# Attention on fp32r halves, sums kept as features by tokens, and dense products before the first half unit

## The chip, the cores and the metric

The kernel runs on one core of a Trainium2 chip. The metric is the device time of one execution in microseconds (us). The core has five engines with a queue each: TensorE (PE; its weight loads are shown apart as PEld), VectorE (DVE), ScalarE (ACT), GpSimd (POOL) and SyncE (SP), which here issues nearly all the transfers. Each engine works through its own program in order and waits on semaphores that the others raise.

## What is computed

A macaron block of two layers on x of 4 x 1024 tokens x 128 features: token mixing, attention, token mixing, then a mixture of experts, a linear recurrence and a mixture of experts again. Only the attention is touched by the change:

```python
q = (x @ w_q).reshape(B, S, N_HEAD, HEAD_DIM).transpose(0, 2, 1, 3)     # 16 heads of 8
k = (x @ w_k).reshape(B, S, N_KV_HEAD, HEAD_DIM).transpose(0, 2, 1, 3)  # 4 of 8
v = (x @ w_v).reshape(B, S, N_KV_HEAD, HEAD_DIM).transpose(0, 2, 1, 3)
q = _apply_rope(q)
k = _apply_rope(k)
k = jnp.repeat(k, N_GROUP, axis=1)
v = jnp.repeat(v, N_GROUP, axis=1)
scores = jnp.einsum('bhqd,bhkd->bhqk', q, k) * scale
attn = jax.nn.softmax(scores, axis=-1)
out = jnp.einsum('bhqk,bhkd->bhqd', attn, v)
out = out.transpose(0, 2, 1, 3).reshape(B, S, D_MODEL)
return out @ w_o
```

with S = 1024 and x the layer-normed input; the result is added to the input.

## The kernel before, in words

The program is a row of stages. Each is a block in which every engine has its own program, and the next block begins when all engines are through. Three stages matter here.

**Project** (`project_stage`). Eight chunks of 512 tokens are normed, turned, multiplied by the weights of queries, keys and values, and rotated. To get the precision of f32 from bf16 products, queries and keys are split into three bf16 parts (`PARTS = 3`): ScalarE copies the rotated values to bf16, VectorE subtracts (`rest`), ScalarE copies the rest, GpSimd subtracts again. SyncE stores the parts to DRAM and loads them back, each repeated three times, so that one product over 9 x 8 = 72 rows forms all nine cross terms.

**Attend** (`attention_stage`). There are U = 16 units: a batch element and a key head, with its G = 4 query heads. Each unit has two halves of 512 queries. Two kinds of score products are made. The first pass (`pass1`, tiles `attend_s`) puts 128 queries on the output partitions and 1024 keys along the row, as two products of 512 columns; VectorE takes the maximum of each row (`take_maximum`, L822), 16 tiles a half unit, in two buffers. The second (`scores`, L746, `attend_st`) puts 128 keys on partitions and 512 queries along the row, with two more rows of 74 that carry minus the maxima; ScalarE takes the exponential from PSUM (L896), and `values` (L756) multiplies by v, with the sums of the four heads in four groups of 32 output columns, and a column of ones in v that gives the denominator. A half unit has KT = 8 key tiles of 128 keys. The first pass runs one unit ahead of the second, in the same loop: in each key tile TensorE issues, in this order, two score products, the sums of the key tile before, two more score products, two tiles of the first pass (four products). Unit 0's first pass is done alone before the loop: 32 tiles, called the prologue here. The last unit has no first pass beside it.

The maxima of a half unit are turned by TensorE into 16 rows (`turn_maxima`), negated and split into two bf16 parts by VectorE (`split_maxima`, L839 and L841), and put by SyncE into rows 72 and 73 of the query operand (`put_maxima`). The sums of a half unit are copied out of PSUM by VectorE (L848, once per half unit), turned by TensorE in four pieces into tokens by features (`turn_sums`), inverted (L854) and scaled (L857) into the tile `attended`.

**Attended out** (`attention_out_stage`). ScalarE gathers four units' values per chunk, TensorE turns them, ScalarE copies, TensorE multiplies by w_o, VectorE adds to x and takes the statistics for the next norm; the factors of that norm end the stage.

The order of all this is written out by hand. SyncE works through one list: per unit six transfers for the first pass of two units ahead (`load1`), six for the second pass (`load2`), the maxima, and three that fill regions for the mixture of experts.

## Time and profile before

| | us |
|---|---|
| median of 3 runs | 1608.8 (1608.57 to 1609.71) |
| the profiled execution | 1609.15, span 1607.3 |
| PE busy | 1406.7 (88%) |
| DVE busy | 1115.1 (69%) |
| ACT busy | 909.8 (57%) |
| POOL busy | 341.4 (21%) |
| row maxima (L822), 512 instructions | 603.1, mean 1220 ns |
| exponentials (L896), 992 of 1024 | 538.4, mean 594 ns |

### The profile page before, as it was taken

The numbers are of one execution on the slowest core, as the hardware profiler recorded it, in microseconds if no ns is written. First come the engines' busy times: TensorE is split into PE (matmuls) and PEld (weight loads), VectorE is DVE, ScalarE is ACT, GpSimd is POOL, SyncE is SP. The second block draws the span as 40 slices with busy tenths as digits, with TensorE's granted clock in tenths as the row PEclk, the third lists the DMA queues.
The fourth block names the chain that finished last, engine by engine and source line by source line (L and its number), as shares of the span: only waits on it lengthen the run. The fifth ranks groups of instructions, "written<-read, shape, count | busy, mean of one in ns | idle before, by whom it ended". The sixth has DMA issues, their size and how long they took to land. (4 is left out here: it accounts for less than half of the span.)

```text
span 1607.3 us, 29663 instructions
## 1 busy us (share of the span) xinstructions
PE 1406.7 (88%) x8144; PEld 747.1 (46%) x8145; DVE 1115.1 (69%) x2102; ACT 909.8 (57%) x1999; POOL 341.4 (21%) x343
## 2 busy tenths in 40 slices
PE   4778999999999999999999776969997379879991
PEld 3431233333333333333332454649997255579991
DVE  4879788888888888888885366655554576635552
ACT  5340677777777777777778773425443443334450
POOL 2250000000000000000000022754444206734444
PEclk9895999999999999999999987979999679989996
DMA  6623222121122212122200000112221301122215
GB/s 229 261 72 93 72 83 83 39 80 60 67 82 82 82 37 79 60 70 82 82 19 2 0 1 14 52 56 63 60 59 32 105 1 46 52 63 61 60 50 160
DMA packets 72180, 110.43 MB, mean 69 GB/s; under 512 B 14738, under 2 KB 54936, under 8 KB 69424
## 3 DMA queue, kind: packets, MB, share of 16 engines
q1 hardware_dynamic: 63408, 92.66, 17.8%
q0 software_dynamic: 8704, 16.93, 3.2%
q8 instruction: 34, 0.56, 0.1%
q14 instruction: 34, 0.28, 0.1%
HBM read 51.59 MB, written 58.73 MB: 69 GB/s over the span
## 5 line engine op out<-in xcount | busy, mean ns | idle before, releaser
L822 DVE TENSOR_REDUCE attend_maxima<-attend_s 128x1 f32<-128x1024 f32 x512 | 603.1, 1220 | 100.1 <-PE attend_s L730 99.2
L896 ACT ACTIVATE attend_weights<-attend_st 128x512 f32<-128x512 f32 x992 | 538.4, 594 | 227.7 <-PE attend_st L746 227.7
L746 PE MATMUL attend_st<-mix_q,mix_k 74*128 74x512 bf16 x992 | 309.8, 387 | 0.3 <-ACT attend_weights L896 0.3
L730 PE MATMUL attend_s<-mix_k,mix_q 72*128 72x512 bf16 x1024 | 281.5, 396 | 12.8 <-SPq L63 7.9
L756 PE MATMUL attend_pv<-attend_weights,attend_v 128*32 128x512 f32 x2048 | 274.5, 608 | 0.6 <-ACT attend_weights L896 0.6
L746 PEld LDWEIGHTS attend_st<-mix_q,mix_k 74*128 74x128 bf16 x992 | 77.5, 97 | 311.1 <-ACT attend_weights L896 280.1
L1502 POOL DMA_INDIRECT results<-moe_y,moe_index x144 | 141.4, 982 | 187.3 <-DVE moe_y L1279 179.2
L730 PEld LDWEIGHTS attend_s<-mix_k,mix_q 72*128 72x128 bf16 x1024 | 98.1, 99 | 154.6 <-DVE attend_maxima L822 31.7
L1262 DVE TENSOR_TENSOR moe_hidden<-moe_silu,moe_up 128x352 f32<-128x352 f32 x144 | 75.1, 521 | 125.2 <-ACT moe_silu L1468 121.0
L711 POOL COPY attend_v<-mix_values 128x256 f32 (+1 forms) x16 | 6.4, 400 | 699.7 <-PE attend_pv L756 697.5
L1468 ACT ACTIVATE moe_silu<-moe_gate 128x352 f32<-128x352 f32 x144 | 66.8, 464 | 148.9 <-PE moe_up L1373 148.9
L1396 PE MATMUL moe_down<-w_down,moe_ht 128*128 (+1 forms) x864 | 121.0, 276 | 0.1
L1396 PEld LDWEIGHTS moe_down<-w_down,moe_ht 128*128 128x128 f32 (+1 forms) x864 | 107.7, 191 | 1.2 <-issue 0.5
L1494 POOL DMA_INDIRECT regions<-recur_moe_rows,recur_moe_slot x64 | 61.4, 959 | 85.0 <-DVE recur_moe_slot L1189 65.7
L1494 POOL DMA_INDIRECT regions<-mix_moe_rows,mix_moe_slot x64 | 62.6, 978 | 57.8 <-DVE mix_moe_slot L1189 38.6
L1384 PE MATMUL moe_ht<-ident,moe_hidden 128*128 128x128 f32 (+1 forms) x432 | 71.2, 273 | 3.1 <-issue 2.6
L756 PEld LDWEIGHTS attend_pv<-attend_weights,attend_v 128*32 128x32 f32 x2048 | 40.4, 108 | 68.6 <-issue 67.1
L1269 DVE TENSOR_TENSOR moe_xt_lower<-moe_turn,moe_xt_upper 128x128 fp32r<-128x128 f32 x144 | 42.0, 292 | 41.7 <-ACT moe_xt_upper L1480 35.5
L1369 PE MATMUL moe_gate<-mix_upper_gate,moe_xt_upper 128*128 x144 | 59.7, 415 | 0.8 <-DVE moe_xt_lower L1269 0.4
L1429 ACT ACTIVATE moe_sh_silu<-moe_gate 128x512 f32<-128x512 f32 (+1 forms) x48 | 28.6, 596 | 56.2 <-PE moe_up L1314 56.2
L1390 PE MATMUL moe_turn<-ident,moe_rows 128*128 128x128 f32 x144 | 40.3, 280 | 20.6 <-DMA moe_rows<-regions 19.0
L1474 ACT ACTIVATE moe_ht<-moe_ht 128x256 f32<-128x256 f32 x144 | 54.5, 379 | 5.7 <-PE moe_ht L1384 5.3
(220 smaller groups left out, 1919.4 us busy)
## 6 DMA issues: line engine op xcount, KB each, us to landing
regions<-filler SPq DMA_DIRECT2D x58, 585.0 KB, 4.7
mix_q<-query_parts SPq DMA_DIRECT2D x96, 192.0 KB
moe_rows<-regions SPq DMA_DIRECT2D x144, 65.0 KB, 1.8
...
```

Of the source, the lines that this page charges most:

```text
L730: last = pe.matmul(s1_ps[m % 2][:, j * CH:(j + 1) * CH], q1[n % 2][:, half, r, t * P:(t + 1) * P], k1[n % 2][:, j * CH:(j + 1) * CH], star ...
L746: pe.matmul(bank, k2[n % 2][:, kt * P:(kt + 1) * P], q2[n % 2][:, half, r, :], start=True, stop=True).then_inc(s["st_full"], 1)
L756: last = pe.matmul(pv_ps[r * 32:(r + 1) * 32, :], v2[n % 2][:, kt, :], weights[kt % 2][:, r, :], start=(kt == 0), stop=(kt == KT - 1))
L822: dve.reduce_max(maxima[n % 2][:, half, m % G, m // G:m // G + 1], s1_ps[m % 2][:, :], AX.X)\
L896: act.activation(weights[kt % 2][:, r, :], score_bank(i, n, m * 4 + r)[0], ACT.Exp, scale=SCALE)\
L1262: dve.tensor_tensor(hidden[j % 2][:, :], silu[j % 2][:, :], up_ps[j % 2][:, 0:F], ALU.mult)\
L1369: pe.matmul(out[j % 2][:, 0:F], xt_upper[j][:, :], upper, start=True, stop=False)
L1384: last = pe.transpose(ex_ht_ps[0:width, h, :], hidden[(j - 1) % 2][:, first:first + width], k.ident[:, :])
L1396: last = pe.matmul(down_ps[j % 2][:, 0:D], ht[j % 2][0:width, h, :], w["down"][0:width, ds(e, 1), h, :].rearrange("p a f -> p (a f)"), sta ...
L1468: act.activation(silu[j % 2][:, :], gate_ps[j % 2][:, 0:F], ACT.Silu).then_inc(x["ex_silu_done"], 1)
L1494: pool.indirect_dma_start(slots[:, :], bass.IndirectOffsetOnAxis(m["slot"][c][:, n:n + 1], 0), m["rows"][c][:, n, :], None).then_inc(scatt ...
L1502: pool.indirect_dma_start(results[:, :], bass.IndirectOffsetOnAxis(index[j][:, :], 0), y[j][:, :], None, bounds_check=B * T * CHOICES - 1, ...
```

## The change

- Queries and keys are split into two fp32r parts in place of three bf16 parts. The contraction has 2 x 2 x 8 = 32 rows and two for the maxima, 34 in all, and each operand is held twice, on partitions 0 to 33 and on 64 to 97 (`SIDE`). The first pass uses one side for each half of the keys; the second pass uses the lower side for heads 0 and 1 and the upper side for heads 2 and 3, in turn. The two parts are f32 in memory, and the second remainder and its operations are gone from the project stage.
- The two rows of ones in `k2`, and rows of zeros for the first pass, come by transfers at the start of the project stage in place of two memsets of GpSimd. Buffers of the project stage lie in the tile `attended`.
- The maxima are negated and split before they are turned; ScalarE copies the turned maxima out of PSUM. They share the bank of the sums. The score products have three banks instead of two.
- The sums are copied by ScalarE and sent to DRAM as features by tokens (four transfers a half unit). They are loaded back as 128 features x 512 tokens, with the denominators of all heads apart; VectorE inverts these, TensorE spreads them over the features with a table of ones (`widen`), VectorE multiplies, and TensorE multiplies by w_o. Six of the eight chunks do this within the last unit, one step per key tile; the other two are left to the stage `attended out`.
- Between the prologue and the first half unit TensorE makes 12 f32 products of the identity with itself, 128 x 128, into a bank that the next product overwrites (`warm`).

```diff
-PARTS = 3
+PARTS = 2
 SPLIT = PARTS * PARTS * HD
 AUG = SPLIT + 2
+SIDE = 64
+PAIRS = G // 2
+ROWS = SIDE + AUG
 VW = 32
...
+    def load1(self, sp, u, j):
 
         unit_q, unit_k = self.qd[ds(u, 1), :, :, :, :, :], self.kd[ds(u, 1), :, :, :]
-        for a in range(PARTS):
-            rows = slice(a * HD * PARTS, (a + 1) * HD * PARTS)
-            sp.dma_start(kk[rows, :], unit_k.rearrange("u d i t -> (u d i) t")).then_inc(sem, 16)
-
-            sp.dma_start(q[rows, :, :, :], unit_q[:, :, a, :, :, :].rearrange("u d (b h) r t -> (u d) b (h r t)", b=1)
-                         .to_broadcast([HD, PARTS, G * T])).then_inc(sem, 16)
+        for side in range(2):
+            for a in range(PARTS):
+                rows = slice(side * SIDE + a * HD * PARTS, side * SIDE + (a + 1) * HD * PARTS)
+                sp.dma_start(self.k1[j][rows, :].bitcast(F32),
+                             unit_k[:, :, :, side * CH:(side + 1) * CH].rearrange("u d i t -> (u d i) t"))\
+                  .then_inc(self.q1_in[j], 16)
+                sp.dma_start(self.q1[j][rows, :, :, :].bitcast(F32),
+                             unit_q[:, :, a, :, :, :].rearrange("u d (b h) r t -> (u d) b (h r t)", b=1)
+                             .to_broadcast([HD, PARTS, G * T])).then_inc(self.q1_in[j], 16)
...
+            pair = slice(side * PAIRS, (side + 1) * PAIRS)
+            for a in range(PARTS):
+                rows = slice(side * SIDE + a * HD * PARTS, side * SIDE + (a + 1) * HD * PARTS)
+                sp.dma_start(self.k2[j][rows, :].bitcast(F32), unit_k.rearrange("u d i t -> (u d i) t"))\
+                  .then_inc(self.q2_in[j], 16)
+                for half in range(2):
+                    sp.dma_start(self.q2[j][rows, half, :, :].bitcast(F32),
+                                 unit_q[:, :, a, half:half + 1, pair, :].rearrange("u d h r t -> (u d) h (r t)")
+                                 .to_broadcast([HD, PARTS, PAIRS * CH])).then_inc(self.q2_in[j], 16)
...
-                    pool.wait_ge(s["q_split2"], n)
-                    pool.tensor_tensor(parts[:, 2, :], rest[c][:, :], parts[:, 1, :], ALU.subtract)\
-                        .then_inc(s["q_split3"], 1)
+                    pool.wait_ge(s["q_split1"], n)
+                    pool.tensor_tensor(parts[:, 1, :].bitcast(F32R), rot[c][:, :], parts[:, 0, :], ALU.subtract)\
+                        .then_inc(s["q_split2"], 1)
...
-                    dve.tensor_tensor(rest[c][:, :], rot[c][:, :], q_parts[(n - 1) % QB][:, 0, :], ALU.subtract)\
-                       .then_inc(s["q_rest"], 1)
...
+    def send(self, sp, o_sb, u, half, sent):
+        for g in range(G):
+            sp.dma_start(self.sums[ds(u, 1), g, :, half * CH:(half + 1) * CH].rearrange("u r t -> (u r) t"),
+                         o_sb[g * 32:g * 32 + HD + 1, :]).then_inc(sent, 16)
+
+    def load(self, sp, n, loaded):
+        sums = self.sums[n // 2 * HKV:(n // 2 + 1) * HKV, :, :, n % 2 * CH:(n % 2 + 1) * CH]
+        sp.dma_start(self.rows[:, n, :], sums[:, :, 0:HD, :].rearrange("u g d t -> (u g) d t")).then_inc(loaded, 16)
+        sp.dma_start(self.dens[n // 4][n % 4 * 32:n % 4 * 32 + H, :],
...
+    def invert(self, dve, tile, rows):
+        return dve.reciprocal(self.recip[tile][rows, :], self.dens[tile][rows, :])
+
+    def widen(self, pe, n, wide):
+        rows = slice(n % 4 * 32, n % 4 * 32 + H)
+        return pe.matmul(wide, self.spread[rows, :], self.recip[n // 4][rows, :], start=True, stop=True)
+
+    def normalize(self, dve, n, wide):
+        return dve.tensor_tensor(self.cols[n % 2], self.rows[:, n, :], wide, ALU.mult)
+
+    def project(self, pe, w, n, out):
+        for j in range(TC):
+            last = pe.matmul(out[:, j * P:(j + 1) * P], self.cols[n % 2][:, j * P:(j + 1) * P], w["o"][:, :],
+                             start=True, stop=True)
+        return last
...
+        def place(r):
+
+            return slice(r % 2 * SIDE, r % 2 * SIDE + AUG), r // 2
+
+        def head(r):
+
+            return r % 2 * PAIRS + r // 2
...
+            def half_unit(i, n, half, before):
                 u = unit(i, n)
-                if exists(i, n + 2):
+                if half == 0 and not exists(i, n + 1):
+                    sp.wait_ge(s["dens_set"], nth(2))
+                    for j in range(2):
+                        sp.wait_ge(o_out[j], nth(SENT * HKV * attended.EARLY // 2))
+                    for c in range(attended.EARLY):
+                        attended.load(sp, c, rows_in)
+                if half == 1 and exists(i, n + 2):
 
                     sp.wait_ge(s["s1_full"], nth(u * 32 + 32))
                     units.load1(sp, u + 2, n % 2)
-                if exists(i, n + 1):
+                if half == 0 and exists(i, n + 1):
 
                     after(sp, s["pv_done"], u * 16)
                     units.load2(sp, u + 1, (n + 1) % 2)
-                put_maxima(i, n, 1)
-                if exists(i, n + 2):
+                if before:
+                    bn, bhalf = before
+                    sp.wait_ge(s["o_copied"], nth(unit(i, bn) * 2 + bhalf + 1))
+                    attended.send(sp, o_sb[bhalf], unit(i, bn), bhalf, o_out[bhalf])
+                if exists(*following(i, n, half)[:2]):
+                    put_maxima(*following(i, n, half))
...
+            def fill(n, half, m, into):
+
+                t, r = m // G, m % G
+                for side in range(2):
+                    rows = slice(side * SIDE, side * SIDE + AUG)
+                    last = pe.matmul(into[:, side * CH:(side + 1) * CH],
+                                     q1[n % 2][rows, half, head(r), t * P:(t + 1) * P],
+                                     k1[n % 2][rows, :], start=True, stop=True)
+                last.then_inc(s["s1_full"], 1)
...
+            def warm(out, count):
+
+                for _ in range(count):
+                    pe.matmul(out, k.ident[:, :], k.ident[:, :], start=True, stop=True)
...
+                pe.wait_ge(s["m_split"], nth(h + 1))
+                after(pe, s["m_copied"], h)
+                after(pe, s["o_copied"], h - 1)
...
+                rows, g = place(r)
+                back = (1, 0, 2)[m] if m < BANKS else BANKS - m - 1
+
+                after(pe, s["exp_done"], unit(i, n) * 64 + half * 32 - back)
+                pe.matmul(st_ps[m % BANKS][:, :], k2[n % 2][rows, kt * P:(kt + 1) * P],
+                          q2[n % 2][rows, half, g, :], start=True, stop=True).then_inc(s["st_full"], 1)
...
+                if kt == 0 and exists(*following(i, n, half)[:2]):
+
+                    pe.wait_ge(s["m_copied"], nth(u * 2 + half + 2))
+                elif kt == 0:
+                    pe.wait_ge(s["o_copied"], nth(u * 2 + half))
...
+            def between(i, n, half, kt, tile):
+
+                step = half * KT + kt
+                if exists(i, n + 1):
+                    pass1(i, n + 1, half, 2 * kt + tile)
+                elif tile == 1 and 1 <= step <= 2 * attended.EARLY:
+                    if step % 2:
+                        widen(step // 2)
+                    else:
+                        project(step // 2 - 1)
...
                     scores(i, n, half, kt, 0)
+                    between(i, n, half, kt, 0)
                     scores(i, n, half, kt, 1)
-                    all_first = not more and (half or kt)
-                    if all_first:
-                        scores(i, n, half, kt, 2)
-                        scores(i, n, half, kt, 3)
+                    scores(i, n, half, kt, 2)
...
+            warm(st_ps[0][:, :P], 12)
...
+                h = unit(i, n) * 2 + half
+                dve.wait_ge(s["s1_max"], nth((h + 1) * TILES))
+                after(dve, s["m_turned"], h)
+                found = maxima[:, half, :, :, :].rearrange("p a g t -> p (a g t)")
+                dve.tensor_scalar(minus[:, 0, :].bitcast(F32R), found, -1.0, None, ALU.mult).then_inc(s["m_upper"], 1)
+                dve.wait_ge(s["m_upper"], nth(h + 1))
+                dve.scalar_tensor_tensor(minus[:, 1, :].bitcast(F32R), found, -1.0, minus[:, 0, :],
                                          ALU.mult, ALU.subtract).then_inc(s["m_split"], 1)
...
+            attended.invert(dve, 0, slice(0, P)).then_inc(s["inverted"], 1)
+            attended.invert(dve, 1, slice(0, 64)).then_inc(s["inverted"], 1)
...
+            def copy_sums(i, n, half):
+
+                u = unit(i, n)
+                act.wait_ge(s["pv_done"], nth((u * 2 + half + 1) * KT))
+                after(act, o_out[half], u * SENT)
+                act.activation(o_sb[half][:, :], pv_ps[:, :], ACT.Copy).then_inc(s["o_copied"], 1)
+
+            def copy_maxima(i, n, half):
+
+                u = unit(i, n)
+                act.wait_ge(s["m_turned"], nth(u * 2 + half + 1))
+                if half:
+                    act.wait_ge(m_in[0], nth((u + 1) * MIN))
+                else:
+                    after(act, m_in[1], u * MIN)
+                act.activation(minus_m[:, :], maxima_ps, ACT.Copy).then_inc(s["m_copied"], 1)
...
+                        if kt == 1 and r == 0 and exists(*following(i, n, half)[:2]):
+                            copy_maxima(*following(i, n, half))
+                    if kt == 0 and before:
+                        copy_sums(i, *before)
```

On TensorE, around the second key tile of a half unit, before (`attend_s` is the first pass, `attend_st` the scores, `attend_pv` the sums, `attend_small` the turned maxima):

```order
L746 MATMUL attend_st<-mix_q,mix_k 128x512 x2
L730 MATMUL attend_s<-mix_k,mix_q 128x512 x4
L738 MATMUL attend_small<-ident,attend_maxima 16x128
L746 MATMUL attend_st<-mix_q,mix_k 128x512 x2
L756 MATMUL attend_pv<-attend_weights,attend_v 32x512 x4
```

And after the change, in the same place, to the middle of the third key tile:

```order
L809 MATMUL attend_s<-mix_k,mix_q 128x512 x2
L830 MATMUL attend_pv<-ident,attend_minus 32x128
L839 MATMUL attend_st<-mix_q,mix_k 128x512
L851 MATMUL attend_pv<-attend_weights,attend_v 32x512 x4
L839 MATMUL attend_st<-mix_q,mix_k 128x512
L809 MATMUL attend_s<-mix_k,mix_q 128x512 x2
L839 MATMUL attend_st<-mix_q,mix_k 128x512 x2
```

The first pass stands between the first and the second score, and between the third and the fourth; the sums come last in a key tile. The maxima are turned ahead of the fourth score and of the sums of key tile 0.

On TensorE in the last unit after the change (`mix_q_parts` and `mix_k_parts` hold the inverted denominators, the normed features and the table of ones there):

```order
L839 MATMUL attend_st<-mix_q,mix_k 128x512 x3
L650 MATMUL attend_s<-mix_q_parts,mix_k_parts 128x512
L830 MATMUL attend_pv<-ident,attend_minus 32x128
L839 MATMUL attend_st<-mix_q,mix_k 128x512
L851 MATMUL attend_pv<-attend_weights,attend_v 32x512 x4
L839 MATMUL attend_st<-mix_q,mix_k 128x512 x3
L657 MATMUL attend_s<-w_o,mix_q_parts 128x128 x4
```

Where the last unit had only scores and sums, a product of the output's projection now stands in each of 12 key tiles, between the third and the fourth score.

## Rows read from the trace of the kernel before

**Rows 1.** Windows: length, then busy time (instructions) by engine, granted clock, DMA share, GB/s.
```profile
119.00:157.00 38.00, 32.88 (x66) 4.34 (x64) 37.87 (x34) 0.64 (x2) 0.00 (x0) 0.50 0.30 90
172.00:860.00 688.00, 688.00 (x3892) 217.05 (x3891) 593.82 (x616) 508.28 (x938) 5.60 (x14) 1.00 0.20 66
```
**Rows 2.** Timeline of PE, one key tile: start us, length us, what, records.
```profile
854.38 0.65 PE L746 MATMUL attend_st<-mix_q,mix_k 74*128 74x512 bf16 x2
854.96 1.06 PE L756 MATMUL attend_pv<-attend_weights,attend_v 128*32 128x512 f32 x8
855.96 0.60 PE L746 MATMUL attend_st<-mix_q,mix_k 74*128 74x512 bf16 x2
856.40 1.03 PE L730 MATMUL attend_s<-mix_k,mix_q 72*128 72x512 bf16 x4
857.27 0.65 PE L746 MATMUL attend_st<-mix_q,mix_k 74*128 74x512 bf16 x2
```
**Rows 3.** Timeline of DVE in the attention stage.
```profile
119.09 28.25 DVE L822 TENSOR_REDUCE attend_maxima<-attend_s 128x1 f32<-128x1024 f32 x24 [2.24 <-PE attend_s L730]
147.26 0.27 DVE L839 TENSOR_SCALAR attend_minus_m<-attend_small 16x128 bf16<-16x128 f32 x1
...
185.98 0.68 DVE L848 COPY attend_o_sb<-attend_pv 128x512 f32<-128x512 f32 x1
...
857.04 2.35 DVE L822 TENSOR_REDUCE attend_maxima<-attend_s 128x1 f32<-128x1024 f32 x2 [0.53 <-PE attend_s L730]
...
867.96 0.68 DVE L848 COPY attend_o_sb<-attend_pv 128x512 f32<-128x512 f32 x1
...
901.35 0.69 DVE L848 COPY attend_o_sb<-attend_pv 128x512 f32<-128x512 f32 x1 [12.77 <-PE attend_pv L756]
```
**Rows 4.** Timeline of PE in the experts: fp32r products of 352 columns.
```profile
1150.10 0.33 PE L1370 MATMUL moe_gate<-w_gate,moe_xt_upper 128*128 x1
1150.26 0.32 PE L1369 MATMUL moe_up<-mix_upper_up,moe_xt_upper 128*128 x1
```
**Rows 5.** Timeline of PE in the second token mix: f32 products.
```profile
936.87 1.02 PE L308 MATMUL mix_key<-mix_xk,w_mix_k 128*128 128x512 f32 x2
937.73 1.05 PE L312 MATMUL mix_gate<-w_mix_r,mix_xr 128*128 128x128 f32 x8
```
**Rows 6.** Timeline of ACT in the last unit.
```profile
878.93 1.09 ACT L896 ACTIVATE attend_weights<-attend_s 128x512 f32<-128x512 f32 x2
879.92 1.09 ACT L896 ACTIVATE attend_weights<-attend_st 128x512 f32<-128x512 f32 x2
```
**Rows 7.** Timeline of DVE, end of the project stage.
```profile
116.16 0.69 DVE L549 TENSOR_TENSOR mix_k_parts<-project_k_rest,mix_k_parts 128x512 bf16<-128x512 f32 x1 [0.69 <-ACT mix_k_parts L602]
```
**Rows 8.** Timeline of SP's queue: issues of transfers.
```profile
107.04 0.79 SPq L406 DMA_DIRECT2D mix_q<-query_parts  x1
...
125.28 7.74 SPq L413 DMA_DIRECT2D query_parts<-mix_q_parts  x12
```
**Rows 9.** Timeline of PE, f32 products at the lower clock.
```profile
934.67 1.91 PE L312 MATMUL mix_gate<-w_mix_r,mix_xr 128*128 128x128 f32 x8
936.38 0.65 PE L229 MATMUL mix_turn<-ident,mix_xn 128*128 128x128 f32 x4
```
**Rows 10.** Timeline of PE: the first score products after the prologue.
```profile
155.69 1.06 PE L746 MATMUL attend_st<-mix_q,mix_k 74*128 74x512 bf16 x2
```
**Rows 11.** Windows at the start of the loop, columns as in rows 1.
```profile
162.00:168.50 6.50, 6.50 (x22) 1.52 (x19) 2.36 (x2) 2.17 (x4) 0.00 (x0) 0.50 0.45 134
168.50:175.00 6.50, 6.50 (x37) 2.18 (x36) 4.71 (x4) 4.94 (x10) 0.00 (x0) 1.00 0.01 3
```
**Rows 12.** Line 114's instructions: duration ns min/median/max, first and last start, forms.
```profile
L114 DVE RECIPROCAL rstd<-root x9: 178/352/354, 14.8 to 1306.9; 128x32 f32<-128x32 f32 x5, 128x8 f32<-128x8 f32 x4
```
**Rows 13.** Timeline of DVE, end of the stage attended out.
```profile
922.43 0.19 DVE L115 SCALAR_TENSOR_TENSOR shift<-mean,rstd 128x32 f32<-128x32 f32 x1
```
**Rows 14.** A window in the second token mix, columns as in rows 1.
```profile
946.00:951.00 5.00, 4.56 (x35) 3.81 (x34) 4.93 (x11) 4.97 (x12) 2.33 (x2) 1.00 0.00 2
```

389 lines of the change are left out of this document (175 added, 214 removed).

## The prediction

> **What bounds the kernel now.** I read the engine shares by window first, then the timelines of the engines inside one step, then the granted clock. From 172 to 860 us, the part in which a unit's attention runs beside the maxima of the next one, TensorE is busy for all 688 us at full clock, VectorE for 593.8 and ScalarE for 508.3 [rows 1]. So TensorE sets the pace there. One key tile of 128 keys repeats with a step of 2.89 us (854.38 to 857.27) [rows 2]: 0.58 for two score products up to the start of the weighted sums, 1.00 for the eight records of the sums, 0.44 for two more score products, 0.87 for the four products of the maxima. The last two give 0.216 us for one product of 512 columns. Eight of them are 1.73, so the sums with the changeover before and after them take 2.89 - 1.73 = 1.16. VectorE stands still 0.53 us a key tile, waiting for TensorE; its two maxima start 1.175 apart where nothing interrupts them (24 in 28.25 us) [rows 3]. The sums are copied out once per half unit: copy 1 of 32 starts at 185.98, copy 30 at 867.96 [rows 3], 29 half units of 23.52 us. That period times about 30 is what the change works on.
>
> **The pairs of products (the large term).** Three bf16 thirds become two fp32r halves, so a score product contracts 34 rows, and its operands stand on partitions 0 to 33 or 64 to 97. The numbers of products stay: 4 scores and 4 maxima products a key tile. What they cost hangs on two things. First, an fp32r product: with 352 columns two of them start 0.16 apart [rows 4], where 352 columns at the bf16 pace would be 0.216 x 352/512 = 0.149; I add the difference and take 0.229 for 512 columns. Second, whether a product on the lower partitions runs beside one on the upper. No row shows that for partitions. The nearest is the sums: eight records of 512 columns, each with 32 output columns, take 1.00 us, while two records of an f32 product with 128 output columns take 0.86 (936.87 to 937.73) [rows 5]; four products with separate output columns thus cost about as much as one. So separate parts of the array do run at once in this kernel, and I take it that separate row halves do. The order of a key tile is then score | maxima pair | score pair | maxima pair | score | sums: five slots in place of eight. 5 x 0.229 + 1.16 = 2.30 us of TensorE a key tile (8 x 0.229 + 1.16 = 2.99 if nothing pairs).
>
> The Trainium skill, TensorEngine Tiling (Array Packing), Overview, promises up to twice the speed for a contraction of at most 64 rows; TensorE: Matmul & The Clock Gate, Part 3, What overlaps and what doesn't, says weight loads go under running products only where the row group differs, which would put loads in the open here. Every bf16 product has its own load on the same rows as the one before, and they still start 0.216 apart [rows 2], so this trace contradicts the second rule for bf16; what it would give for fp32r is the first rival below.
>
> **What is late next.** VectorE: 2 x 1.175 = 2.35 us a key tile, 18.8 a half unit. Its copy of the sums (0.68), the reciprocal (0.25) and the scaling leave it; negating and splitting the maxima stays, 0.6 us (147.26 to the next maximum) [rows 3], now between two half units. ScalarE takes 0.98 to 0.99 for two exponentials (878.93 to 879.92) [rows 6], 15.8 a half unit, plus a copy of the sums at 0.6 and one of the maxima at 0.3: 16.7, below VectorE. The tightest chain on TensorE: a maximum ends, the pair that waited for its bank (0.23), a score (0.23), the sums with changeovers (1.16), a score (0.23), the next pair to its end (duration about 0.4): 2.25, and it may take 2.35. So VectorE should have no gap in an ordinary key tile, with 0.1 to spare. At the start of a half unit it will: ScalarE copies the sums of the last half unit after its first four exponentials (they come at about 2.0 us), the transpose of the maxima waits for that copy and a third score behind it, ScalarE copies the transposed maxima (ready at about 3.6), and the sums of key tile 0 wait for this copy, since they share a bank. TensorE then reaches the pair for maximum 4 at about 5.3, it is filled at 5.7, and VectorE wanted it at 5.3: 0.4, and perhaps 0.1 to 0.3 after it. Half unit: 18.8 + 0.6 + 0.4 + 0.4 (what the 0.1 of slack doesn't hold) = 20.2. The floor is 19.4 (VectorE alone); the upper end of this case is 21. 29 x (20.2 - 23.52) = -96.3 us.
>
> **The project stage.** It drops the second remainder: a VectorE subtraction and a ScalarE copy per chunk, and of the keys' chain one subtraction and one copy. TensorE paces the chunks, so only the end counts. The stage ends with the last subtraction for the keys at 116.16 [rows 7], and the removed copy and subtraction ahead of it take 1.5 + 0.7 with waits; -2.5 us. The load of the first unit doubles its queries (about 1.05 MB against 0.59) in eight transfers; a query load keeps SyncE 0.79 us [rows 8]. It starts earlier by the same shortening, so I cost it at nothing, and at +3 if it lands after the barrier. Bounds for the part: -4 to +3.
>
> **Prologue and dense products.** The 32 maxima of unit 0 run at 1.175 either way, with TensorE at half clock (0.50 granted from 119 to 157) [rows 1]. Then come 12 f32 products of 128 x 128 that nothing reads, 24 records. At half clock eight such records take 1.71 us (934.67 to 936.38) [rows 9]: 24 x 0.213 = 5.1 us on TensorE, and nothing hides them except the last two maxima, which no score waits for. Before, the first half unit took from its first score at 155.69 [rows 10] to copy 1 at 185.98 [rows 3], 30.3, that is 6.8 more than 23.5; the clock was at half until 168.5 under full load and rose then [rows 11]. If the dense products bring the rise forward by their own length, the first half unit pays 5.1 + about 3.5 of low clock + 20.2 = 29: -1 us. Bounds: +5 (they warm nothing) to -4.
>
> **The last unit.** It has no next maxima, and gets the output projection of six chunks in 12 of its 16 key tiles: a f32 product of 512 columns (0.86) [rows 5] or 4 of 128 (eight records: half of 1.71 [rows 9], 0.86). TensorE a key tile: score pair 0.23, score 0.23, the extra 0.86 with a changeover 0.09, score 0.23, sums 1.16 = 2.80, above ScalarE's 1.97. 12 x 2.80 + 4 x 1.97 = 41.5. VectorE must invert the sums first: its reciprocal takes 0.178 for 8 and 0.352 for 32 elements a partition [rows 12], 7.25 ns each, so 3.8 us for 512, twice in a row ahead of the first product; TensorE waits in order, some 1.5 and then 2 us: +3.6. In all 45 against 33.4 (copy 30 to copy 32 at 901.35) [rows 3]: +11.7, bounds +4 to +15.
>
> **The end of attention.** Before: from 901.35 to the shift at 922.43 [rows 13], 21.1 us for 8 chunks. After: 2 chunks, but in a chain: copy 0.6, four sends at 0.64 on SyncE (12 in 7.74) [rows 8] and some 2 to land, barrier 1, four loads 4.7, a reciprocal 3.8, the product at low clock 2.1, 0.7, projection 1.9, two adds with sums 3.2, the factors 2.0: 24.6. +3.5, bounds -3 to +8. Removing the gather, the turns and six chunks is thus eaten by the round trip. SyncE has 39 transfers a unit instead of 19, at 0.6 about 24 of 40 us, with the maxima's four needed 16 us after they are ready: hidden.
>
> **Sum.** -96.3 - 2.5 - 1 + 11.7 + 3.5 = -84.6 against this execution's 1609.15 us (span 1607.3, 1.85 around it) = 1524.6; the median of the runs is 0.35 below it: 1524.
>
> **Rivals.** *Weight loads in the open.* Two loads must go in one slot of 0.229, and a f32 record of 128 x 128 with its load costs 0.11 (half of 1.71 for eight) [rows 9], so pairs need 0.22: no reserve. If a load shows in each of the five slots, a key tile is 2.30 + 5 x 0.11 = 2.85, the half unit 23.2, and the sum about 1611; if in the three pairs alone, 2.63 and 21.5 and 1562. For it: no reserve. Against: loads hide in [rows 2, 4]. Centre 1575.
>
> *No pairing at all.* 2.99 a key tile, 24.3 with the transpose: 29 x 0.8 = +23 instead of -96: 1644. For it: no row shows row halves side by side. Against: output columns do.
>
> *The clock falls (slower).* The place is the steady part: five slots and the sums stream for some 2.1 us in 2.4, and the prologue, with TensorE busy for 32.9 of 38 us, stayed at half clock for 38 us [rows 1]. At half clock a key tile is 4.4. With a share f of key tiles there, the half unit is 0.9 + 8 x (2.4 + 2.0 f); it decides from f = 0.21, where it is 23.5. With f = 0.5 it is 28.1: +133 instead of -96, about 1750. Against: from 946 to 951 TensorE was busy for 4.56 of 5 us, with gaps, and kept 1.00 [rows 14], and at low clock TensorE would be the bound and full, as when it rose at 168.5.
>
> **How the numbers follow.** Forecast as summed 0.64; loads in the open 0.17 (0.15 of it faster); no pairing 0.09; clock 0.07; something unnamed 0.03, mostly faster. Faster by over 0.2% (3.2 us, about what a measurement of this kernel can tell from none): 0.82; within: 0.02; slower: 0.16. The forecast's own range: half unit 19.4 to 21 gives -23 to +23, the small bounds add some 8 to each side if they fall together; 1498 to 1556. To hold 8 in 10 the top reaches into the open loads: 1590.
>
> **What would show it.** Right: first maxima and score products in pairs that start within some ns, a key tile of 2.35 to 2.45, VectorE over 95% busy from 170 on, copies of the sums 20.2 apart, granted clock 1.00 from about 165 to the last unit; the last unit at 45 with gaps of VectorE's reciprocals of 3.8; 24 us from the last sums to the shift. Wrong: pairs 0.2 or more apart (no pairing), a slot of over 0.3 (loads), half clock between 180 and 700, a reciprocal under 1 us, SyncE as the releaser of the first product of a half unit.

## The result: 1576.2 us, a gain under half of the forecast one

The changed kernel takes 1576.2 us, the median of 6 executions (1565.8 to 1931.8), the kernel before 1608.7 (6, 1606.3 to 1609.7). The ratio is 0.977, 95% interval 0.974 to 0.979. This ratio leaves out two executions of the changed kernel at 1930.5 and 1931.8 us, in which TensorE's mean granted clock was 0.68 in place of 0.91 to 0.92; they are a finding of their own and are taken up below. The forecast was 1524 with a range of 1498 to 1590: the range held, the size did not. The profiled execution took 1583.7 us (span 1581.8), 25.5 less than the profiled one before; the forecast was 84.6 less.

The steady part, in windows of the changed kernel (length, then busy time by engine, granted clock, DMA share, GB/s; the second to fourth are in the last unit, the last at the end of attention):
```profile
172.00:790.00 618.00, 615.85 (x3773) 240.01 (x3773) 559.41 (x527) 504.32 (x994) 5.61 (x14) 1.00 0.30 91
792.90:816.80 23.90, 23.90 (x77) 8.59 (x69) 8.83 (x14) 9.84 (x19) 0.00 (x0) 0.50 0.02 5
816.80:820.20 3.40, 3.40 (x20) 1.09 (x17) 0.69 (x1) 2.17 (x4) 0.00 (x0) 1.00 0.00 0
820.20:874.80 54.60, 53.06 (x166) 18.54 (x166) 8.32 (x23) 22.55 (x42) 0.00 (x0) 0.50 0.01 2
...
876.00:896.00 20.00, 5.86 (x20) 3.99 (x20) 8.71 (x20) 1.60 (x2) 0.00 (x0) 0.56 0.11 32
```
Against [rows 1] VectorE rose from 86% to 90.5% busy, not to over 95%, with TensorE at 99.7%; and in the last unit the clock is at half for 78.5 us.

The copies of the sums, now ScalarE's, give the periods (timeline of ACT, line 966: start, length):
```profile
180.02 0.60 ACT L966 ACTIVATE attend_o_sb<-attend_pv 128x512 f32<-128x512 f32 x1 [0.23 <-PE attend_pv L851]
...
793.79 0.60 ACT L966 ACTIVATE attend_o_sb<-attend_pv 128x512 f32<-128x512 f32 x1 [0.47 <-PE attend_pv L851]
...
837.25 0.60 ACT L966 ACTIVATE attend_o_sb<-attend_pv 128x512 f32<-128x512 f32 x1 [1.30 <-PE attend_pv L851]
...
874.29 0.60 ACT L966 ACTIVATE attend_o_sb<-attend_pv 128x512 f32<-128x512 f32 x1 [3.00 <-PE attend_pv L851]
```
Copy 1 to copy 30 is 613.77 us for 29 half units, 21.16 each; before it was 681.98, 23.52 [rows 3]. The account, profiled execution against profiled execution:

| part | before | after | difference | forecast |
|---|---|---|---|---|
| up to copy 1 | 185.98 | 180.02 | -6.0 | -3.5 |
| 29 half units | 681.98 | 613.77 | -68.2 | -96.3 |
| last unit, copy 30 to 32 | 33.39 | 80.50 | +47.1 | +11.7 |
| copy 32 to the shift | 21.08 | 22.08 | +1.0 | +3.5 |
| rest of the span | 684.9 | 685.4 | +0.6 | 0 |
| sum | | | -25.5 | -84.6 |

Two terms miss: the half unit by 28 us, and the last unit by 35 in this execution. Three other executions took 1565.8 to 1568.7 at a mean clock of 0.918 to 0.922 against 0.905 here. From 0.905 to 0.919 is 0.028 of the span less at half clock (two levels, 0.5 apart), 44 us. Profiled executions of nearly the same kernel had last units of 71.3 us at a mean clock of 0.912 (`e1` below) and 51.8 at 0.925 (`f1`), so the difference probably lies there; no trace shows these three executions.

One key tile in the steady part, first TensorE, then ScalarE and VectorE (start us, length us, what, records, what ended the idle time before it):
```profile
401.61 0.50 PE L839 MATMUL attend_st<-mix_q,mix_k 34*128 34x512 f32 x1
401.62 0.73 PE L809 MATMUL attend_s<-mix_k,mix_q 34*128 34x512 f32 x2
401.95 0.63 PE L839 MATMUL attend_st<-mix_q,mix_k 34*128 34x512 f32 x2
402.20 0.62 PE L809 MATMUL attend_s<-mix_k,mix_q 34*128 34x512 f32 x2
402.80 0.50 PE L839 MATMUL attend_st<-mix_q,mix_k 34*128 34x512 f32 x1
403.23 1.07 PE L851 MATMUL attend_pv<-attend_weights,attend_v 128*32 128x512 f32 x8
404.23 0.50 PE L839 MATMUL attend_st<-mix_q,mix_k 34*128 34x512 f32 x1
...
402.15 2.06 ACT L986 ACTIVATE attend_weights<-attend_st 128x512 f32<-128x512 f32 x4 [0.55 <-PE attend_st L839]
...
405.00 2.35 DVE L921 TENSOR_REDUCE attend_maxima<-attend_s 128x1 f32<-128x1024 f32 x2 [0.25 <-PE attend_s L809]
```
Products do start in pairs: the first score at 401.61 and a maxima product at 401.62, where [rows 2] had them 0.216 apart. The first maxima product of the tile stands on the same partitions as score 0, 0 to 33, and with all operands there no two products start together (`e4` below); so the partner of score 0 is the second one, which stands behind it in the program. The pairs thus begin one product earlier than the forecast had them. The step is 2.61 us, not 2.35. Read the chain: score 0 starts at 401.61; its exponential starts at 402.15 and ends 0.60 later, at 402.75; score 3 starts at 402.80; the sums follow at 403.23 and the next score 0 at 404.23. There are three score banks, so score 3 writes the bank from which exponential 0 reads. The chain closes on itself: 0.54 + 0.60 + 0.05 + 0.43 + 1.00 = 2.62. VectorE waits 0.25 in it. That chain is theory A; its rival, theory B, is TensorE's own work, with no wait in it.

### The profile page after: what moved, and what is told of

Read it like the earlier page. It is cut to its first block and busy times, and to the rows that moved or that the text cites. A ratio compares the mean times of both kernels' runs of the same rounds, so it can differ in the third digit from the quotient of the medians.

```text
span 1581.8 us, 30112 instructions
## 1 busy us (share of the span) xinstructions
PE 1364.7 (86%) x8024; PEld 791.4 (50%) x8025; DVE 1085.7 (69%) x2007; ACT 893.7 (56%) x2013; POOL 338.3 (21%) x343
## 5 line engine op out<-in xcount | busy, mean ns | idle before, releaser
L986 ACT ACTIVATE attend_weights<-attend_st 128x512 f32<-128x512 f32 x1024 | 531.7, 600 | 161.4 <-PE attend_st L839 159.5
L839 PE MATMUL attend_st<-mix_q,mix_k 34*128 34x512 f32 x1024 | 380.5, 461 | 2.7 <-ACT attend_weights L986 1.5
L839 PEld LDWEIGHTS attend_st<-mix_q,mix_k 34*128 34x128 f32 x1024 | 172.2, 190 | 341.5 <-ACT attend_weights L986 290.7
L809 PE MATMUL attend_s<-mix_k,mix_q 34*128 34x512 f32 x1024 | 310.2, 462 | 16.4 <-DVE attend_maxima L921 10.7
L851 PE MATMUL attend_pv<-attend_weights,attend_v 128*32 128x512 f32 x2048 | 285.9, 632 | 1.7
L809 PEld LDWEIGHTS attend_s<-mix_k,mix_q 34*128 34x128 f32 x1024 | 126.4, 190 | 45.9 <-DVE attend_maxima L921 30.0
L1467 PEld LDWEIGHTS moe_ht<-ident,moe_hidden 128*128 128x128 f32 (+1 forms) x432 | 52.6, 136 | 10.8 <-issue 7.4
```

What stands on the lines that cost most here:

```text
L809: last = pe.matmul(into[:, side * CH:(side + 1) * CH], q1[n % 2][rows, half, head(r), t * P:(t + 1) * P], k1[n % 2][rows, :], start=True, ...
L839: pe.matmul(st_ps[m % BANKS][:, :], k2[n % 2][rows, kt * P:(kt + 1) * P], q2[n % 2][rows, half, g, :], start=True, stop=True).then_inc(s[" ...
L851: last = pe.matmul(pv_ps[head(r) * 32:(head(r) + 1) * 32, :], v2[n % 2][:, kt, :], weights[kt % 2][:, r, :], start=(kt == 0), stop=(kt == ...
L986: act.activation(weights[kt % 2][:, r, :], st_ps[(kt * 4 + r) % BANKS][:, :], ACT.Exp, scale=SCALE)\
L1467: last = pe.transpose(ex_ht_ps[0:width, h, :], hidden[(j - 1) % 2][:, first:first + width], k.ident[:, :])
```

## Experiments

### Is it the chain, or the order of the row groups?

`e1_alternate` swaps the two products of a maxima tile, so that the products of a key tile form four neighbouring pairs of different partitions:
```diff
-                for side in range(2):
+                for side in (1, 0):
                     rows = slice(side * SIDE, side * SIDE + AUG)
```

> The changed kernel with one edit: of the two products of a first-pass tile, the one on the upper partitions comes first, so that all eight products of a key tile alternate between the lower and the upper side (four pairs in place of three pairs and two alone). Its profile before this edit: a key tile takes 2.61 us, the sums are copied every 21.16 us. Theory A (a chain through ScalarE sets the key tile): score 0 to its exponential 0.54, exponential 0.60, handoff 0.05, score 3 to the sums 0.43, sums 1.00 = 2.61; the fourth score needs the bank of score 0, so TensorE's own sum doesn't matter: key tile stays 2.61 within 0.03, copies 21.1, the time changes by under 6 us. Theory B (TensorE's own sum sets it, five slots and dearer changeovers): one slot less, 0.23, key tile about 2.38, copies about 19.4, 50 us less.

Measured: 1571.0 and 1572.9 us (two more executions at half clock, 1934 and 1944), copies 21.16 us apart, key tile 2.60 to 2.61. Nothing moved. That fits theory A, which expected it, but does not decide: in the changed kernel score 0 already starts beside a maxima product, so the edit had no slot to save, and theory B as corrected by that would expect no change either.

`e2_sums_first` puts the sums ahead of score 3, and `e3_both` does both edits:
```diff
-                    scores(i, n, half, kt, 3)
                     if kt:
                         values(i, n, half, kt - 1)
                     elif before:
                         values(i, *before, KT - 1)
+                    scores(i, n, half, kt, 3)
```

> The changed kernel with one edit: the sums of the key tile before are issued ahead of score 3 instead of behind it. Theory A (chain through ScalarE): score 3 no longer waits in front of the sums for exponential 0 (it waited 0.14 us in each key tile); what is left is TensorE's own sum of five slots and changeovers, 2.61 - 0.14 = 2.47 us, copies every 20.0, 34 us less. Theory B (TensorE's own sum): nothing changes, 2.61. A third possibility: the later score 3 makes its exponential late for the sums behind it; then the key tile grows over 2.61.

Measured: 1969.7 to 1970.6 us in all four. While the clock was full the copies stood 23.5 us apart, not nearer. Now score 3 and its exponential come late, and score 2 of the next key tile, which writes the bank from which exponential 3 reads, waits for it (TensorE):
```profile
252.77 0.49 PE L839 MATMUL attend_st<-mix_q,mix_k 34*128 34x512 f32 x1 [0.22 <-ACT attend_weights L986]
```
This is the third possibility of the expectation in another form: the wait moved and grew. At 301.6 us the clock fell for 894 us, and a half unit took 36.9:
```profile
172.00:300.00 128.00, 114.50 (x708) 40.73 (x700) 107.03 (x100) 94.09 (x185) 1.21 (x3) 1.00 0.26 80
310.00:860.00 550.00, 539.12 (x1928) 180.10 (x1927) 297.62 (x270) 260.06 (x507) 2.81 (x7) 0.50 0.18 53
```

> Both edits: sides alternate, and the sums go ahead of score 3. Theory A: the chain is loosened and TensorE's sum is 2.47 - 0.23 = 2.24, so VectorE's two maxima become the bound at 2.36 us a key tile; half unit 18.9 + 0.3 for the split of the maxima + about 0.3 around the copies = 19.5, 29 x (21.16 - 19.5) = 48 us less than the changed kernel. Theory B: 2.38 as with the alternation alone. If the chip doesn't run the two sides side by side at all, no change.

`e3_both` did the same (copies 23.55, clock down from 348.6; 1940 to 2053 us). The forecasts of theory A for these two edits missed, and the runs neither confirm nor refute the chain.

### The exponential in the chain, longer and shorter

Two edits change only exponential 0 of each key tile: a copy of one column ahead of it, or half of its columns. They ran with 36 dense products (`e11`, `e12`) and again with 12 and a filled start, explained below (`f3`, `f4`):
```diff
                     for r in range(G):
                         act.wait_ge(s["st_full"], ...)
+                        if r == 0:                                   # e11, f3
+                            act.activation(delay[:, 0:1], k.eps[:, 0:1], ACT.Copy)
...
+                        part = slice(0, CH // 2 if r == 0 else CH)   # e12, f4
```

> As the changed kernel with 36 dense products, plus a copy of one column by ScalarE (about 0.1 to 0.2 us) ahead of the first exponential of each key tile. ScalarE stands still 0.55 us in a key tile, so its own sum has room. Theory A (the chain score 0, exponential 0, score 3, sums): the key tile grows by the whole copy, 2.61 to 2.71 or 2.81, the half unit by 0.8 to 1.6. Theory B (TensorE's own sum of slots and changeovers): the room takes it, 2.61 stays.

> As the changed kernel with 36 dense products, but the first exponential of each key tile takes 256 of its 512 columns (the other half of those weights is a constant 1, so the output is another). It ends 0.2 us earlier. Theory A: the wait of score 3 (0.14 us) goes and the key tile falls to TensorE's own sum, 2.47, or less if that sum is smaller, down to VectorE's 2.36: half unit 18.9 to 20.0 in place of 21.16. Theory B: 2.61 stays.

Both ran at half clock. There the half unit took 34.01 us with the longer and 32.04 with the shorter exponential, against 33.39 without an edit (`e9` below, the same 36 dense products): +0.08 and -0.17 a key tile. So exponential 0 is in the path at half clock, but the open question was full clock.

> Filled start, and on ScalarE a copy of one column ahead of the first exponential of each key tile. Theory (at full clock the key tile is the chain score 0, exponential 0, score 3, sums): the copy stands in that chain, each key tile is longer by its 0.07 to 0.2 us and the interval between two copies of the sums goes from 21.16 to 21.8 to 22.8 us. Rival (TensorE's own work sets the key tile, with products that wait on nothing): ScalarE has 0.55 us to spare in a key tile, and the interval stays at 21.2.

> Filled start, and the first exponential of each key tile works on 256 of its 512 columns (the other half of those weights is left at 1, so the output is another). Theory: the exponential goes from 0.60 to about 0.35 us inside the chain, and the key tile from 2.61 to between 2.36 and 2.47, so the interval of the copies falls from 21.16 to between 18.9 and 20.0 us, where VectorE's maxima (2.35) are the next bound. Rival (TensorE's own work sets it): no change, 21.1 to 21.2.

`f3` fell to half clock at 166.7 us in the profiled execution (1955.7 and 1970.0 us), so its question at full clock has no answer. `f4` took 1532.9 and 1540.3 us at full clock, ratio 0.955 (0.952 to 0.957), and its copies stand 20.20 us apart, against 21.14 in `f1`, the same start with whole exponentials. ScalarE first, then TensorE and VectorE:
```profile
406.31 1.85 ACT L994 ACTIVATE attend_weights<-attend_st 128x256 f32<-128x256 f32 x4 [0.23 <-PE attend_st L843]
408.70 1.85 ACT L994 ACTIVATE attend_weights<-attend_st 128x256 f32<-128x256 f32 x4 [0.54 <-PE attend_st L843]
...
408.16 0.50 PE L843 MATMUL attend_st<-mix_q,mix_k 34*128 34x512 f32 x1
...
409.31 0.39 PE L843 MATMUL attend_st<-mix_q,mix_k 34*128 34x512 f32 x1
409.63 1.07 PE L855 MATMUL attend_pv<-attend_weights,attend_v 128*32 128x512 f32 x8
410.62 0.50 PE L843 MATMUL attend_st<-mix_q,mix_k 34*128 34x512 f32 x1
...
406.55 14.44 DVE L928 TENSOR_REDUCE attend_maxima<-attend_s 128x1 f32<-128x1024 f32 x12 [0.82 <-PE attend_s L811]
```
Exponential 0 fell from 0.60 to 0.38 us, and the key tile from 2.61 to between 2.38 and 2.46 in turn (408.16 to 410.62 is one of 2.46). Theory B said no change, and falls. Two bounds now lie side by side. VectorE makes twelve maxima in a stretch of 14.44 us, busy for 14.13 of it, 2.41 for two. The chain with its shorter exponential comes to 0.54 + 0.38 + 0.05 + 0.43 + 1.00 = 2.40. Which of them holds the half unit up is not shown. The interval came out just above the 18.9 to 20.0 expected, because the key tile with the turned maxima takes 3.2 to 3.3 us, where the changed kernel has 2.85 to 2.95.

### What the pairs are worth, and the dense products

`e5_no_dense` leaves the 12 dense products out. `e4_one_side` keeps them and puts all operands on partitions 0 to 33, so that no product has a partner:
```diff
-            warm(st_ps[0][:, :P], 12)                                        # e5
...
-            return slice(r % 2 * SIDE, r % 2 * SIDE + AUG), r // 2
+            return slice(0, AUG), r // 2                                     # e4
```

> The changed kernel with every score and first-pass product on the lower partitions (0 to 33), so that none can run beside another; heads 2 and 3 are computed from the queries of heads 0 and 1, and both halves of the first pass from the first half of the keys, so the output is another. It prices the pairing. If pairs overlap fully now (five slots), three slots of 0.23 come back: 2.61 - 0.14 + 0.69 = 3.16 us a key tile, copies every 25.6, about 130 us more. If the pairs don't overlap, it stays at 2.61. A value between says how much of a slot a pair saves.

> The changed kernel without the 12 dense products between the prologue and the first half unit. In the changed kernel the granted clock rose at 154.6 us, inside these products (151.5 to 155.9), and fell at 792.9; the kernels with longer waits in a key tile (sums first) fell in mid loop and never came back, though TensorE was then 98% busy. Theory C (paired products of 34 rows do not raise the clock by themselves, the dense ones of 128 rows do): without them the loop runs at half clock from the start in every execution, about 36 us a half unit in place of 21.2, 1930 to 2060 us. Rival (a full queue raises it within some 13 us, as in the kernel before): 4.4 us are saved, a few key tiles at half clock cost about as much, 1565 to 1575.

Windows, `e4_one_side` first, then `e5_no_dense`:
```profile
172.00:860.00 688.00, 688.00 (x1966) 325.56 (x1966) 303.29 (x274) 286.49 (x517) 2.80 (x7) 0.50 0.15 45
```
```profile
172.00:860.00 688.00, 688.00 (x2661) 274.48 (x2659) 395.94 (x372) 360.11 (x702) 4.01 (x10) 0.50 0.19 58
```
Both are at half clock with TensorE busy all the time: 2306.6 to 2308.7 us and 1915.6 to 1939.1 (ratio 1.197, 1.190 to 1.205). At the same clock a half unit takes 45.2 us without pairs and 33.4 with them. That is 11.8 us, 1.48 a key tile; eight unpaired products stand 0.427 apart at half clock, so pairs save 3.46 of the eight slots, where the forecast had three. The 0.427 is from the stream of `e4_one_side`, two products in 0.86 us or less (timeline of TensorE; from score 0 to the sums it takes 3.71, and 2.20 in `e5_no_dense`, which stands second):
```profile
400.03 0.79 PE L839 MATMUL attend_st<-mix_q,mix_k 34*128 34x512 f32 x1
400.62 1.05 PE L809 MATMUL attend_s<-mix_k,mix_q 34*128 34x512 f32 x2
401.48 1.05 PE L839 MATMUL attend_st<-mix_q,mix_k 34*128 34x512 f32 x2
402.33 1.05 PE L809 MATMUL attend_s<-mix_k,mix_q 34*128 34x512 f32 x2
...
403.74 1.94 PE L851 MATMUL attend_pv<-attend_weights,attend_v 128*32 128x512 f32 x8
```
```profile
401.38 0.79 PE L839 MATMUL attend_st<-mix_q,mix_k 34*128 34x512 f32 x1
401.38 1.21 PE L809 MATMUL attend_s<-mix_k,mix_q 34*128 34x512 f32 x2
...
403.58 1.93 PE L851 MATMUL attend_pv<-attend_weights,attend_v 128*32 128x512 f32 x8
```
So pairing is real; its size at full clock alone was not measured. The Trainium skill, TensorEngine Tiling (Array Packing), Overview, says up to twice the speed for a contraction of at most 64 rows. Eight slots became 4.54 here, 1.76 times, which agrees.

And the dense products are what makes the change a gain at all: without them all four executions took 19 to 21% longer than the kernel before. Half clock lasted from 113.4 us for 1055 us in the profiled one.

### Can the clock be held more surely?

`e6_dense_each_tile` puts one dense product ahead of score 0 of each key tile, and `e9_changed_36` makes 36 in place of 12 ahead of the loop (`e10` is `e8` below with 36):
```diff
+                if r == 0:
+                    warm(st_ps[m % BANKS][:, :P], 1)                         # e6
...
-            warm(st_ps[0][:, :P], 12)
+            warm(st_ps[0][:, :P], 36)                                        # e9
```

> The changed kernel with one dense product (f32, 128 x 128, two records, read by nothing) ahead of score 0 in each key tile, 256 in all. It costs TensorE 0.21 us and perhaps a changeover of 0.1 in a key tile, on the chain: 2.61 becomes 2.82 to 2.95, copies 22.8 to 23.9 apart. Theory C: the clock is held at 1.00 through the loop in every execution, so all executions lie within 0.5% of one another, at 1566 + 29 x 8 x 0.25 = 1624 with a last unit like the changed kernel's, and up to 40 less if the clock holds in the last unit too. Rival (the clock falls by the waits of TensorE and not by what kind of product it makes): the longer key tile has no shorter waits, and single executions at 1930 and more come as before.

> The changed kernel with 36 dense products between prologue and first half unit in place of 12. Of the changed kernel's own executions some stayed at half clock through the loop (mean granted clock 0.67, 1931 us) and the others not (0.92, 1566), also with a dense product in every key tile of the loop. Theory C: in those executions the short burst missed the rise, and nothing in the loop can make up for it; with a burst three times as long (about 5 + 5 us, the later part at full clock) every execution rises: all six at 1566 + 5 = 1571 to 1590, none near 1930. Rival (the clock is lost later, somewhere in the loop, by chance): as many low executions as before.

> The late projection with two dense products in each key tile of the last unit, and 36 dense products after the prologue. Each part as measured: 1563.5 + 5 = 1569 in every execution by theory C, 2.5% below the kernel before; by its rival one in four at 1930.

`e6`: 1654 to 1677 us in three executions and 2111 in the fourth, ratio 1.035 (1.026 to 1.044). The clock was full from 155.9 to 896.6, the copies 24.47 apart, so each dense product costs 0.41 us of the key tile; and one execution fell all the same. `e9` refutes what I had expected: all five executions ran the loop at half clock (1931 to 1943 us), and so did five of six of `e10` (the sixth 1573.4). Both were timed on another chip than `e1`, `e7` and `e8`, so the number of dense products is not separated from the chip; the kernel before took its usual 1608.6 us there. Windows of `e9_changed_36`:
```profile
156.00:162.00 6.00, 6.00 (x54) 5.80 (x54) 0.00 (x0) 0.21 (x1) 0.00 (x0) 1.00 0.01 3
162.00:165.00 3.00, 2.96 (x12) 1.15 (x10) 2.96 (x3) 2.35 (x5) 0.00 (x0) 0.97 0.00 0
165.00:172.00 7.00, 7.00 (x28) 2.22 (x27) 4.01 (x4) 3.78 (x8) 0.00 (x0) 0.50 0.16 42
172.00:860.00 688.00, 688.00 (x2660) 274.75 (x2660) 396.03 (x372) 359.16 (x700) 4.00 (x10) 0.50 0.20 59
```
The clock rises within the dense products (154.6 us), and falls at 164.8, in key tile 1. From 161.26 until the first sums at 165.93 TensorE makes 34-row products alone, at the pace of VectorE's maxima. Once down, 688 us of a fully busy TensorE did not raise it. The next theory was that this stretch must be filled.

`f1_filled_start` keeps 12 and puts six dense products where key tile 0 of the first half unit has no sums, and one ahead of each score of key tile 1:
```diff
                     elif before:
                         values(i, *before, KT - 1)
+                    else:
+                        warm(pv_ps[:, P:2 * P], 6)
...
+                if isinstance(i, int) and i == n == half == 0 and kt == 1:
+                    warm(st_ps[m % BANKS][:, :P], 1)
```

> The changed kernel (12 dense products before the first half unit) with the first two key tiles of that half unit filled too: 6 dense products where key tile 0 has no sums, and one ahead of each of key tile 1's four scores. Theory (what drops the clock in some executions is that stretch, in which sums are missing and products wait for VectorE's maxima): every execution keeps the granted clock at 1.00 from about 155 us to the last unit, none is at 1930 us, and the time is the changed kernel's 1566 to 1584 us plus some 3 us. Rival (the drop comes by chance anywhere in the loop, as one execution of the kernel with a dense product in every key tile had it): about one execution in three stays near 1930 us whatever stands at the start.

Measured: all six executions at full clock, 1555.3 to 1582.2 us, median 1565.7, ratio 0.973 (0.968 to 0.978). But `f2`, with the same start, had two of ten near 1975, and `f3`, with the same start and 0.1 us more of ScalarE per key tile, had two of two at half clock. With this start and no longer exponential it is 2 of 18 (`f1`, `f2`, `f4`); with the start as the change left it, 6 of 18 (the changed kernel, `e1`, `e7`, `e8`; `e2` and `e3`, whose loops wait more, fell in all eight, in the profiled ones at 301.6 and 348.6 us). That is too few to call the start the cause. The executions were also made on different chips. What decides in one execution whether the clock holds stays open.

### The last unit

`e7_late_projection` takes the projection of all chunks out of the last unit and does it after it; `e8_late_dense` adds two dense products per key tile in the freed places. `f2_filled_last` leaves the projection where it is, and adds to `f1` one dense product ahead of scores 0 and 2 in the last unit:
```diff
-                elif tile == 1 and 1 <= step <= 2 * attended.EARLY:
-                    if step % 2:
-                        widen(step // 2)
-                    else:
-                        project(step // 2 - 1)
+                elif tile == 1 and PAD:                      # PAD = 0 in e7, 2 in e8
+                    warm(wide_ps[0][:, :P], PAD)
...
+                if r % 2 == 0 and not exists(i, n + 1):      # f2
+                    warm(st_ps[m % BANKS][:, :P], 1)
```

> The changed kernel with widening and projection of all eight chunks in the stage behind attention; loads and reciprocals of six chunks stay beside the last unit. The last unit took 80.5 us in the changed kernel's profile, with the clock at half for nearly all of it. If the extra products are what fills the last unit: at full clock it would be ScalarE's 16 x 1.97 + 2 = 33.5, at half clock 2 slots of 0.43, sums and changeovers 2.2: 16 x 3.1 = 50 us. The end grows by six chunks at 2.2 us less the 8.6 us of the round trip that they cover: +5. So 1566 - (63 to 80 - 50) + 5 = 1541 to 1558 if the clock is low in the last unit, 1525 if it holds. If theory C is wrong and the extra products of 128 rows held nothing, the last unit keeps the same clock in both.

> As the late projection, with two dense products (f32, 128 x 128, read by nothing) in each key tile of the last unit. TensorE in a key tile: 0.46 for the scores, 0.43 dense, 1.4 for sums and changeovers = 2.3 at full clock. Theory C: they hold the clock through the last unit, 16 x 2.3 = 37 us, which makes 1566 - 63 + 37 + 5 = 1545 at most and 1528 against a last unit of 80. Rival (only the share of waiting counts): clock low as in the late projection alone, key tile 3.1 + 0.9 = 4.0, last unit 64, 15 us slower than the late projection.

> The same filled start, and in the last unit, which has no products of a next one, a dense product ahead of scores 0 and 2 of each key tile (the attention projection of 12 chunks stays where the change put it). Theory (half of the last unit's 80.5 us is the clock's fall at 792.9): the clock holds through it, its two half units take 44 to 50 us together as they did in the run with late projection and dense products (42.2), and since the end after it stays near 22 us and not 42, the time is 1540 to 1552 us. Rival (the chain of widening, normalising and projecting sets the last unit, not the clock): its two half units stay above 60 us and the time is 1565 or more.

Windows of the last unit, `e7`, then `e8`, then `f2` (up to the fall of its clock):
```profile
792.00:857.00 65.00, 60.51 (x198) 15.39 (x197) 5.00 (x2) 33.53 (x65) 0.00 (x0) 0.50 0.01 3
```
```profile
794.00:836.00 42.00, 41.98 (x249) 17.50 (x249) 3.86 (x2) 32.21 (x63) 0.00 (x0) 1.00 0.02 5
```
```profile
796.70:841.80 45.10, 45.08 (x221) 20.72 (x221) 14.76 (x33) 24.58 (x46) 0.00 (x0) 1.00 0.02 5
```
`e7` took 1586.7 to 1587.0 us (ratio 0.986, 0.983 to 0.989): its last unit is 63.6 us, at half clock from 792.4. `e8` took 1563.3 to 1563.9 (0.972, 0.969 to 0.974; each of the two had one more execution at half clock): with the dense products the clock holds through the unit, which takes 42.2. So the clock is worth at least 21.4 us there, as `e8` does more work than `e7`. But the eight chunks after it run one behind the other, 4.0 us each, and copy 32 to the shift takes 42 instead of 22. `f2` got neither gain: 1578.2 to 1607.3 in eight executions, ratio 0.994 (0.991 to 0.996). Its clock held to 841.8, yet the last unit took 71.1: the dense products come on top of the projection, and a key tile took 4.2 us at full clock, where `f1` below has 3.17. The rival's numbers came in, both of them, but not its reason: up to the fall TensorE was busy for 45.08 of 45.10 us and VectorE for 14.76, so the wait for VectorE in widening, normalising and projecting did not hold the unit up. TensorE's stream with the dense products in it did, and their weight loads also stood 11.7 us in all behind exponentials, whose banks they write. `f1`, with none, had 51.8 (10.2 of it at half clock) and the same end. Its timeline of TensorE gives what the last unit costs at full clock, first a key tile with a part of the projection, then one without:
```profile
829.21 0.73 PE L841 MATMUL attend_st<-mix_q,mix_k 34*128 34x512 f32 x3
829.87 1.16 PE L657 MATMUL attend_s<-w_o,mix_q_parts 128*128 128x128 f32 x8
...
832.38 0.73 PE L841 MATMUL attend_st<-mix_q,mix_k 34*128 34x512 f32 x3
...
841.36 0.73 PE L841 MATMUL attend_st<-mix_q,mix_k 34*128 34x512 f32 x3
842.60 0.50 PE L841 MATMUL attend_st<-mix_q,mix_k 34*128 34x512 f32 x1 [0.51 <-ACT attend_weights L990]
...
844.02 0.73 PE L841 MATMUL attend_st<-mix_q,mix_k 34*128 34x512 f32 x3
```
The first takes 3.17, the second 2.66, and in the second score 3 waits for exponential 0 in the open: the same bank, the same chain.

Of the kernels that leave nothing out, `e8` has a median of 1563.5 us at full clock, `f1` of 1565.7 and the changed kernel of 1567.4, with ratios of 0.972, 0.973 and 0.977 whose intervals touch or overlap. So neither is shown to be better than the change as it was made.

## Why the prediction was right or wrong

- **Half unit: the first of two steps that failed.** The pairs exist, and are worth slightly more than forecast (3.46 slots at half clock, not three), as score 0 has a partner too. The prediction listed TensorE's own sum (2.30), VectorE (2.35) and one chain (2.25), which it led through a maximum, and let VectorE set the key tile. It added up ScalarE's work to 16.7 us a half unit, "below VectorE", and stopped there. But what counts is not that sum; it is the place of the first exponential between score 0 and the bank that score 3 needs. That chain is 2.61. The half unit came to 21.16 against 20.20, 28 us in all. `f4` shows the cause: a shorter exponential 0 shortens the key tile. That `f4` then stands at 20.20, the figure of the forecast, is partly luck. Its ordinary key tiles take 2.38 to 2.46, not 2.35, and in the changed kernel two misses offset each other: eight key tiles of 2.61 are 20.9, not 18.8, and what the change of half units adds is 0.3, not 1.4.
- **Last unit: +47.1, not +11.7, the second step that failed and in the profiled execution the larger.** The forecast priced it at full clock (2.80 a key tile with a part of the projection, 1.97 without) and drew the rival on the clock only for the steady part. In the profiled execution the clock was at half for all but 3.4 of its 80.5 us, and a key tile took 5.7. `f1` shows that the price at full clock was low too: 3.14 to 3.17 with a part of the projection and 2.66 without, the last by the same bank and exponential. That makes 12 x 0.36 + 4 x 0.69 = 7.1 us more, about 48.6. So some 32 of the 80.5 us are the clock's by this estimate. Against this the first product did not wait for the reciprocals in the changed kernel, and 0.3 us in `f1`, where 3.6 was forecast; they took 3.3 us each, not 3.8.
- **Project stage: the number is right, by two misses.** The first product starts at 115.44 in place of 118.02, -2.6 for -2.5. But VectorE's last subtraction ends at 113.11 in place of 116.85 [rows 7], 3.7 earlier and not 2.5, and the first product follows it by 2.3 us in place of 1.2, since it waits for its load, which the forecast put at nothing.
- **Prologue and dense products.** They took 4.4 us (5.1 forecast), and the clock rose within them, at 154.6, so the first half unit paid nothing of the 3.5 us at the lower clock. The path from the first product to copy 1 gained 3.4 where 1 was forecast. The first line is the project stage's last subtraction:
```profile
112.13 0.98 DVE L562 TENSOR_TENSOR mix_k_parts<-mix_attended,mix_k_parts 128x512 fp32r<-128x512 f32 x1 [0.70 <-ACT mix_k_parts L611]
...
115.44 1.22 PE L809 MATMUL attend_s<-mix_k,mix_q 34*128 34x512 f32 x4 [5.61 <-DMA mix_q<-query_halves]
...
151.50 4.42 PE L822 MATMUL attend_st<-ident 128*128 128x128 f32 x24
155.85 0.49 PE L839 MATMUL attend_st<-mix_q,mix_k 34*128 34x512 f32 x1
```
- **End of attention: +1.0 for +3.5.** The round trip of the last two chunks through DRAM sets it, as forecast: the last reciprocal starts when its load has landed, 8.6 us after copy 32 at 874.29. Its issues were dearer in the forecast than in the trace: four sends took 1.35 us of SyncE, not 2.6, and four loads 2.6, not 4.7. The last row answers to [rows 13].
```profile
882.89 3.35 DVE L646 RECIPROCAL mix_q_parts<-mix_q_parts 64x512 f32<-64x512 f32 x1 [23.71 <-DMA mix_q_parts<-attended_sums]
888.40 1.29 DVE L653 TENSOR_TENSOR mix_q_parts<-mix_attended,attended_wide 128x512 f32<-128x512 f32 x2 [2.16 <-PE attended_wide L650]
...
896.37 0.19 DVE L115 SCALAR_TENSOR_TENSOR shift<-mean,rstd 128x32 f32<-128x32 f32 x1
```
- **Rivals.** Open weight loads would have given 2.63 a key tile with loads in the pairs alone, near the 2.61 that came, for another reason: `f4` kept every load and came to 2.38 to 2.46. No pairing is refuted by `e4` and `e5`. The falling clock, given 7 in 100, came true in two executions of six, at 1931 us; by the prediction's rule a half unit wholly at half clock is 36.1 us, where `e5` and `e9` have 33.4.
